# First feed-forward stage: logits and turned tiles reordered, weight splits moved, three normed tiles on ScalarE

## What was changed

- The logits of a tile are made as soon as that tile is split, ahead of the turning of the tile after next, and the wait for the whole set is gone. The low half of the gate's weights is made before the third update of x, and that of the two scales after the routing.
- The scaled tiles (r=3) are turned into four banks, 0, 1, 6 and 7, so that no turning waits for a bank; three are turned, then the first product with the signed weights is made, and then the fourth is turned.
- ScalarE's and VectorE's first split of the query weights, and the factor of the query norms, move from behind the stage into it. The second query weight's low half is made just behind the last normed tile.
- Of the four normed tiles of the second layer's first norm, three are written by ScalarE as rstd * x + shift; GpSimd makes the shift, -mean * rstd, in two multiplications around its own power. The fourth is written by VectorE as before.

```diff
...
@@ -572,11 +574,13 @@
 
 
         def turned_bank(r, t):
+            if r == 3 and t >= 2:
+                return 4 + t
             return (6 if r == 1 else 0) + t % 2
 
         def transpose_tile(pe, r, ready, base, step, t):
             pe.wait_ge(s[ready], base + (t + 1) * step)
-            if t >= 2:
+            if t >= 2 and r != 3:
                 if r:
                     pe.wait_ge(s["xt_low"], TT * (r - 1) + t - 1)
                 else:
...
@@ -754,20 +758,31 @@
             for ho in range(1, NH // NO - 1):
                 for r in range(NO):
                     oproj(ho * NO + r, r)
-            tiles_then_transposes(pe, lambda t: last_heads(ACC, t, owh, owl, 0), 2, 2 * TT)
-
-            pe.wait_ge(s["xt_low"], 2 * TT)
-            pe.wait_ge(s["w_low"], NKV * NU + 1)
-            for t in range(TT):
+            def logits(t):
+                pe.wait_ge(s["xt_low"], TT + t + 1)
+                if t == 0:
+                    pe.wait_ge(s["w_low"], NKV * NU + 1)
+                    pe.wait_ge(s["x_ready"], TT + 3)
                 tok = slice(t * P, (t + 1) * P)
                 for c in range(KC):
                     mm = split3(bank[2][:, t * E:(t + 1) * E], xTh[:, c, tok], xTl[:, c, tok], fgh[:, c, :], fgl[:, c, :], c == 0, c == KC - 1)
-            mm.then_inc(s["f_logits"], 1)
-            pe.wait_ge(s["f_fill"], FILLS)
+                mm.then_inc(s["f_logits"], 1)
+
+            for t in range(TT + 2):
+                if t < TT:
+                    last_heads(ACC, t, owh, owl, 0)
+                if t >= 4:
+                    logits(t - 4)
+                if t >= 2:
+                    transpose_tile(pe, 2, "ln_out", 2 * TT, 1, t - 2)
+            for t in range(2, TT):
+                logits(t)
+            pe.wait_ge(s["f_fill"], FILLS - 1)
             for t in range(TT):
                 mm = nc.tensor.transpose(bank[3][0:KR, t * P:(t + 1) * P], rt3[:, t, :], ident[:])
             mm.then_inc(s["f_turned"], 1)
             pe.wait_ge(s["f_rT"], 1)
+            pe.wait_ge(s["f_fill"], FILLS)
             for t in range(TT):
                 nc.tensor.matmul(bank[4 + t][:], rT[0:KR, t * P:(t + 1) * P], fs16[0:KR, 0, :], start=True, stop=True).then_inc(s["f_inscale"], 1)
 
...
@@ -777,8 +792,7 @@
                 nc.tensor.matmul(bank[2 + t % 2][:], rT[0:KR, t * P:(t + 1) * P], fs16[0:KR, 1, :], start=True, stop=True).then_inc(s["f_outscale"], 1)
             out_scale(0)
             out_scale(1)
-            transposes(pe, 3, "f_y", 0)
-            for t in range(TT):
+            def feed(t):
                 pe.wait_ge(s["xt_low"], 2 * TT + t + 1)
                 pe.wait_ge(s["f_sign"], 1)
                 tok = slice(t * P, (t + 1) * P)
...
@@ -788,6 +802,13 @@
                 mm.then_inc(s["f_out"], 1)
                 if t + 2 < TT:
                     out_scale(t + 2)
+
+            for t in range(TT - 1):
+                transpose_tile(pe, 3, "f_y", 0, 1, t)
+            feed(0)
+            transpose_tile(pe, 3, "f_y", 0, 1, TT - 1)
+            for t in range(1, TT):
+                feed(t)
 
             transposes(pe, 4, "ln_out", 3 * TT)
             pe.wait_ge(s["xt_low"], 4 * TT)
...
@@ -1319,15 +1341,24 @@
                 ve.scalar_tensor_tensor(out=x[:, t, :], in0=bank[ACC[t]][:], scalar=1.0 / (WS * PS), in1=x[:, t, :], op0=ALU.mult, op1=ALU.add).then_inc(s["x_ready"], 1)
             ve.memset(fs16[0:KR], 0.0).then_inc(s["f_fill"], 1)
             ve.memset(rt3, 0.0).then_inc(s["f_fill"], 1)
-            update_and_norm(ve, l0_update, 2, 2)
-
-            ve.wait_ge(s["w_high"], NKV * NU + 1)
-            ve.scalar_tensor_tensor(out=fgl, in0=fgw, scalar=WS, in1=fgh, op0=ALU.mult, op1=ALU.subtract).then_inc(s["w_low"], 1)
+            def l0_step(t):
+                if t == 2:
+                    ve.wait_ge(s["w_high"], NKV * NU + 1)
+                    ve.scalar_tensor_tensor(out=fgl, in0=fgw, scalar=WS, in1=fgh, op0=ALU.mult, op1=ALU.subtract).then_inc(s["w_low"], 1)
+                l0_update(t)
+            update_and_norm(ve, l0_step, 2, 2)
+
             ve.wait_ge(s["f_loaded"], 176)
-            ve.wait_ge(s["f_sign"], 4)
-            low = slice(64, 64 + E)
-            ve.scalar_tensor_tensor(out=fs16[low], in0=fscale[low], scalar=FSC, in1=fs16[low], op0=ALU.mult, op1=ALU.subtract).then_inc(s["f_fill"], 1)
-            ve.wait_ge(s["f_logits"], 1)
+            ve.tensor_tensor(wqk[:], nrm[:, 0:1], nrm[:, 1:2], ALU.mult).then_inc(s["wqk_step"], 1)
+            ve.wait_ge(s["wqk_step"], 1)
+            ve.tensor_scalar(wqk[:], wqk[:], HD ** -0.5 * QS / WS, 0.0, ALU.mult, ALU.add).then_inc(s["wqk_step"], 1)
+            ve.wait_ge(s["wqk_step"], 2)
+
+            def query_weight(n):
+                ve.wait_ge(s["q_high"], n + 1)
+                ve.scalar_tensor_tensor(out=wql[n % NQ], in0=wqr[n % NQ], scalar=WS, in1=wqh[n % NQ], op0=ALU.mult, op1=ALU.subtract).then_inc(s["q_low"], 1)
+
+            ve.wait_ge(s["f_logits"], TT)
             ve.tensor_scalar(rt, bview(2, 16, E)[:, 0:TT, :], 1.0 / WS, 0.0, ALU.mult, ALU.add).then_inc(s["f_raw"], 1)
             ve.wait_ge(s["f_raw"], 1)
             ve.tensor_reduce(rmx, rt, AX_X, ALU.max).then_inc(s["s_max"], 1)
...
@@ -1342,21 +1373,31 @@
             ve.tensor_tensor(rt, rt, over(rmx), ALU.mult).then_inc(s["s_norm"], 1)
             ve.wait_ge(s["s_norm"], NKV + 1)
             ve.tensor_scalar(rt16, rt, RS, 0.0, ALU.mult, ALU.add).then_inc(s["f_fill"], 1)
-            ve.wait_ge(s["f_fill"], 4)
+            ve.wait_ge(s["f_fill"], 3)
             ve.scalar_tensor_tensor(out=rt3[:, :, 32:32 + E], in0=rt, scalar=RS, in1=rt16, op0=ALU.mult, op1=ALU.subtract).then_inc(s["f_fill"], 1)
             ve.tensor_copy(rt3[:, :, 0:E], rt16).then_inc(s["f_fill"], 1)
             ve.tensor_copy(rt3[:, :, 64:64 + E], rt16).then_inc(s["f_fill"], 1)
+            ve.wait_ge(s["f_loaded"], 176)
+            ve.wait_ge(s["f_sign"], 4)
+            low = slice(64, 64 + E)
+            ve.scalar_tensor_tensor(out=fs16[low], in0=fscale[low], scalar=FSC, in1=fs16[low], op0=ALU.mult, op1=ALU.subtract).then_inc(s["f_fill"], 1)
             ve.wait_ge(s["f_turned"], 1)
             ve.tensor_copy(rT[0:KR, :], bank[3][0:KR, :]).then_inc(s["f_rT"], 1)
+
+            def bias(t):
+                ve.tensor_tensor(x[:, t, :], x[:, t, :], fbias, ALU.add).then_inc(s["f_bias"], 1)
+            bias(0)
             ve.wait_ge(s["transposed"], 3 * TT)
             for t in range(TT):
                 ve.wait_ge(s["f_inscale"], t + 1)
                 ve.scalar_tensor_tensor(out=xn[:, t, :], in0=bank[4 + t][:], scalar=1.0 / (RS * FSC), in1=xn[:, t, :], op0=ALU.mult, op1=ALU.mult).then_inc(s["f_y"], 1)
-            for t in range(2):
-                ve.tensor_tensor(x[:, t, :], x[:, t, :], fbias, ALU.add).then_inc(s["f_bias"], 1)
-            split_low(ve, 3)
-            for t in range(2, TT):
-                ve.tensor_tensor(x[:, t, :], x[:, t, :], fbias, ALU.add).then_inc(s["f_bias"], 1)
+            bias(1)
+            bias(2)
+            split_low_tile(ve, 3, 0)
+            split_low_tile(ve, 3, 1)
+            bias(3)
+            split_low_tile(ve, 3, 2)
+            query_weight(0)
 
             def ffn_update(t):
                 ve.wait_ge(s["f_os"], t + 1)
...
@@ -1365,17 +1406,18 @@
                 ve.wait_ge(s["f_prod"], t + 1)
                 ve.wait_ge(s["f_bias"], t + 1)
                 ve.tensor_tensor(x[:, t, :], x[:, t, :], fos[t % 2], ALU.add).then_inc(s["x_ready"], 1)
-            update_and_norm(ve, ffn_update, 3, 4)
-
-            ve.wait_ge(s["f_loaded"], 176)
-            ve.tensor_tensor(wqk[:], nrm[:, 0:1], nrm[:, 1:2], ALU.mult).then_inc(s["wqk_step"], 1)
-            ve.wait_ge(s["wqk_step"], 1)
-            ve.tensor_scalar(wqk[:], wqk[:], HD ** -0.5 * QS / WS, 0.0, ALU.mult, ALU.add).then_inc(s["wqk_step"], 1)
-            ve.wait_ge(s["wqk_step"], 2)
-
-            def query_weight(n):
-                ve.wait_ge(s["q_high"], n + 1)
-                ve.scalar_tensor_tensor(out=wql[n % NQ], in0=wqr[n % NQ], scalar=WS, in1=wqh[n % NQ], op0=ALU.mult, op1=ALU.subtract).then_inc(s["q_low"], 1)
+            for t in range(TT + 2):
+                if t < TT:
+                    ffn_update(t)
+                    norm_stats(ve, 3, t)
+                if t == 0:
+                    split_low_tile(ve, 3, TT - 1)
+                if t == TT:
+                    ve.wait_ge(s["ln_out"], 4 * TT - 1)
+                    norm_out(ve, 3, TT - 1)
+                    query_weight(1)
+                if t >= 2:
+                    split_low_tile(ve, 4, t - 2)
 
             def query_low(n):
                 h = qhead(n)
...
@@ -1826,27 +1866,45 @@
 
             act.wait_ge(s["f_loaded"], 176)
             nc.scalar.activation(fsg, fw, ACT.Sign).then_inc(s["f_sign"], 1)
+            nc.scalar.activation(fgh, fgw, ACT.Copy, scale=WS).then_inc(s["w_high"], 1)
             act.wait_ge(s["f_fill"], 1)
```

(53 more changed lines are left out.)

## The program it belongs to

```
x = x + _L0_attn_ref(_layernorm(x, axis=-1), ...)
x = x + _L0_ffn_ref(_layernorm(x, axis=-1), ...)
x = x + _L1_xattn_ref(_layernorm(x, axis=-1), ctx_4096, ...)
...
def _L0_ffn_ref(x, weight, bias, gate_w, in_channel_scale, out_channel_scale):
    xf = x.reshape(-1, H)
    router_logits = xf @ gate_w.T                      # 8 experts
    routing = jax.nn.softmax(router_logits.astype(jnp.float32), axis=1).astype(x.dtype)
    in_scale = routing @ in_channel_scale
    out_scale = routing @ out_channel_scale
    wb = ste_sign(weight)
    out = xf * in_scale @ wb.T * out_scale + bias
    return out.reshape(B, S, -1)
```

## Where the time went without the edit

| | |
|---|---|
| median of 3 runs | 1586.68 us (1585.95 to 1588.09) |
| profiled execution, its own time | 1588.76 us |
| its span | 1586.9 us |
| TensorE matmul, busy | 1502.6 us (95%) |
| VectorE, busy | 1062.2 us (67%) |
| ScalarE, busy | 903.8 us (57%) |
| GpSimd, busy | 473.3 us (30%) |

### One profiled run, no edit

The page is one execution under the profiler, slowest core; times in us unless marked ns, Lnnn a source line. Parts: engine busy times, 40 slices in busy tenths (PEclk is TensorE's granted clock), DMA queues, the critical chain, the costliest instruction groups (busy, mean ns, idle before and its releaser), DMA issues. The chain is left out here.

```text
span 1586.9 us, 28515 instructions
## 1 busy us (share of the span) xinstructions
PE 1502.6 (95%) x11384; PEld 761.5 (48%) x11384; DVE 1062.2 (67%) x1945; ACT 903.8 (57%) x1646; POOL 473.3 (30%) x360
## 2 busy tenths in 40 slices
PE   4789998987999999999999999999999999999799
PEld 1356664443444444454545454545444444555544
DVE  6788986676656766776677677767776666645522
ACT  6567764335876665666575757565656565433311
POOL 1298880002543332333232223222322222011000
PEclk9999998988999999999999999999999999999899
DMA  9745544842323333433343334333433336501032
GB/s 338 247 133 148 155 125 133 284 124 80 94 88 94 94 77 91 100 94 74 94 100 93 75 87 101 85 81 82 106 88 74 67 94 150 168 2 42 21 101 86
DMA packets 210653, 173.24 MB, mean 109 GB/s; under 512 B 145543, under 2 KB 154152, under 8 KB 208344
## 3 DMA queue, kind: packets, MB, share of 16 engines
q1 hardware_dynamic: 209224, 171.32, 39.0%
q10 hardware_dynamic: 1296, 0.09, 0.1%
HBM read 128.08 MB, written 9.73 MB: 87 GB/s over the span
## 5 line engine op out<-in xcount | busy, mean ns | idle before, releaser
L602 PE MATMUL bank<-area 128*128 128x512 f16 (+2 forms) x1664 | 483.1, 317 | 0.0
L601 PE MATMUL bank<-area 128*128 128x512 f16 (+2 forms) x1664 | 480.7, 318 | 1.5 <-DVE area L1238 1.0
L603 PE MATMUL bank<-area 128*128 128x512 f16 (+2 forms) x1664 | 481.5, 317 | 0.0
L2160 POOL TENSOR_TENSOR area<-area 128x512 f16<-128x512 f32 x128 | 148.9, 1163 | 297.0 <-ACT area L1900 297.0
L601 PEld LDWEIGHTS bank<-area 128*128 128x128 f16 (+1 forms) x1664 | 154.2, 97 | 146.1 <-issue 15.3
L603 PEld LDWEIGHTS bank<-area 128*128 128x128 f16 (+1 forms) x1664 | 154.3, 97 | 120.9
L602 PEld LDWEIGHTS bank<-area 128*128 128x128 f16 (+1 forms) x1664 | 154.4, 98 | 113.2
L1907 ACT ACTIVATE area<-bank 128x512 f16<-128x512 f32 x128 | 76.6, 598 | 219.9 <-PE bank L603 217.7
L1427 DVE SCALAR_TENSOR_TENSOR area<-bank,area 128x512 f16<-128x512 f32 x128 | 88.5, 692 | 152.8 <-ACT area L1901 152.7
L1430 DVE SCALAR_TENSOR_TENSOR area<-bank,area 128x512 f16<-128x512 f32 x128 | 88.2, 689 | 92.2 <-ACT area L1907 92.2
L1899 ACT ACTIVATE area<-bank 128x512 f16<-128x512 f32 x128 | 79.9, 624 | 91.6 <-PE bank L603 91.6
(11 more groups left out here) (228 smaller groups left out, 2792.1 us busy)
## 6 DMA issues: line engine op xcount, KB each, us to landing
area<-in_ctx SPq DMA_DIRECT2D x16, 1024.0 KB, 8.7
xn<-in_ctxT SPq DMA_DIRECT2D x16, 1024.0 KB, 4.9
area<-in_g_q SPq DMA_DIRECT2D x33, 256.0 KB, 2.9
g_pairs<-area SPq DMA_DIRECT2D x33, 256.0 KB, 2.1
Qh<-g_pairs SPq DMA_DIRECT2D x33, 256.0 KB, 2.7
area<-in_qw_q SPq DMA_DIRECT2D x32, 256.0 KB, 2.9
area<-in_scales_q SPq DMA_DIRECT2D x32, 256.0 KB, 4.2
area<-in_qw_o SPq DMA_DIRECT2D x32, 256.0 KB, 4.0
```

Of the source, the lines that this page charges most:

```text
L601: nc.tensor.matmul(ps, lh, rh, start=first, stop=False)
L602: nc.tensor.matmul(ps, lh, rl, start=False, stop=False)
L603: return nc.tensor.matmul(ps, ll, rh, start=False, stop=last)
L2160: pool.tensor_tensor(ksql[:, j, :], ksq[j % 2], ksqh[:, j, :], ALU.subtract).then_inc(s["q_sql"], 1)
```

## Forecast, written ahead of the run

One chain hopping between engines was taken to bound the stage, with TensorE saturated behind it. The terms 1.1 - 0.1 + 1.2 + 1.0 = 3.2 us gave about 1583.4 us, 8 times in 10 between 1581.2 and 1586.4.

## On the chip

New time over old: 0.9964, so close to no change.

The changed kernel took 1581.15 us (median of 20 runs, 1578.13 to 1583.68) where the kernel before took 1586.37 us (median of 20, 1582.20 to 1589.90). The ratio is 0.9964, 95% interval 0.9956 to 0.9972: faster by 4.4 to 7.0 us. The profiled execution took 1578.28 us, its span is 1576.5 us; it is among the fastest of its twenty, while the profiled one of the kernel before (1588.76 us) is among the slower of its own.

A forecast was written before the change was run, and what follows sets the result against it.

The forecast's parts named there:

- the second term of the sum: Second turning to first update: four banks remove TensorE's 0.70 us wait, one turning moves behind the first product; 1.2 us gained.
- First term: Last low half to softmax: with three tiles' logits done earlier 1.1 us goes; the scales' low half costs 0.1 us.
- Third term: Last low half to first query product: with the factor and first query weight done earlier, about 1.0 us goes.
- The norms on ScalarE: VectorE loses three writes, but the fourth scaled tile's low half and a second split replace them; counted as nothing.
- The feared delay through GpSimd: Norms: GpSimd's three dependent steps per tile could hold back ScalarE's queue and end all four tiles later; about 1590.0 us.

The follow-up runs named there:

- the second trace of the changed kernel: The changed kernel as it is, nothing altered, timed and profiled a second time beside the kernel before: 1581.48 us against 1586.67 us, ratio 0.9967.

## Looking back

### Why the forecast fell short, point by point

The forecast was 1583.4 us, 3.2 us less than the first median of the kernel before (1586.68 us), in a range from 1581.2 to 1586.4; the kernel took 1581.15 us, 5.2 us less than the kernel before, timed beside it (1586.37 us). The direction was right, the size was not.

**Main cause.** The stage between the attention's last update of x and the first query product of the second layer is one chain, and the change made it 4.49 us shorter in one trace (38.13 to 33.64 us) and 4.98 us in another (33.15 us). The largest part is the second turning: with four banks, and the first signed product ahead of the fourth turning, the first feed-forward update came 2.33 us sooner behind the routing's scales in one trace (9.89 to 7.56 us), and 2.57 us in the other (7.32 us). Putting the two banks and the old order back into the changed kernel lengthened the stage by 2.51 us, more than any other part did, and left a ratio of 0.9989 (0.9981 to 0.9998) to the kernel before, where the whole change has 0.9964 and 0.9967. That this part is the largest is a reading of the traces: the times alone don't single it out (see below).

**The step that failed: the second term of the sum, the one for the second turning.** It was put at 1.2 us: the first signed product 1.5 us sooner, less 0.3 us for the bias and a query weight on VectorE. It measured 2.33 us in the first trace: 1.79 us from the product's start, nothing lost on VectorE, and 0.54 us from a faster product. The product started 1.79 us sooner: before, it came 4.35 us behind the start of the first turning, and after, with three turnings that run on without a wait, 2.56 us. VectorE gave nothing back: the update began 0.11 us behind the end of the product's last matmul before (362.45 us) and 0.10 us behind it after (354.85 us). These two matmuls, of the kernel before and then of the changed one:

```profile
362.07 0.38 PE L787 MATMUL bank<-area,xTl 128*128 128x512 f16 x1
```

```profile
354.47 0.38 PE L801 MATMUL bank<-area,xTl 128*128 128x512 f16 x1
```

And the product itself ran faster. Its matmuls start 0.43 us apart while the granted clock is 0.50 and 0.22 us apart at 1.00; the mean from its start to the update was 0.66 before and 0.81 after, and the step from the one to the other went from 3.00 to 2.46 us, 0.54 us less. The forecast named this as possible and put no number on it. The Trainium skill, TensorE: Matmul & The Clock Gate, section "Wait — 56ns, not 53.3ns?", gives 426.7 and 215.7 ns from start to start of such matmuls at 1.2 and 2.4 GHz; the trace's 0.43 and 0.22 us agree.

Where the clock rose sooner still, VectorE did become what held the update: in the second trace of the changed kernel, with the clock at 1.00 throughout, the update came 0.35 us behind the product's end, 0.25 us later than in the first, near the loss that had been forecast.

That the earlier rise comes with the four banks and the order is borne out by both directions: in the changed kernel with the two banks and the old order put back the mean fell to 0.62, and in the kernel before with the four banks and the new order alone it was 1.00. How far ahead the clock rises differs between executions, so the 0.54 us is that of one. With the four banks and the new order alone the update gained 2.14 us only, with the clock at 1.00: two bias additions on VectorE held it until 0.75 us behind the product's end. So the change's earlier bias additions are part of the gain.

**First term, right.** Making each tile's logits as soon as it is split was put at 1.1 us, less 0.1 us for the low half of the scales. The softmax began 1.05 us sooner behind the last split, and the step from it to the scales took 0.10 us longer. With the logits made last again the stage grew by 0.91 us.

**Third term, right.** The factor of the query norms and the first query weight, which stood between the last low half and the first query product, were put at 1.0 us. The product came 0.06 us behind the last low half and not 1.12; with them put back, 1.13.

**The norms on ScalarE, nearly right.** Three normed tiles written by ScalarE were counted as nothing, because other work of VectorE takes the place of the three writes. From the first update to the last low half the time went from 15.49 to 15.32 us, 0.17 us. The writes that left VectorE are worth 0.73 us there, as the changed kernel with them back on VectorE shows (16.05 us); the low half of the fourth scaled tile, which now lies there, takes back 0.56 us, as the kernel before with the four banks and the new order alone shows (15.49 to 16.05 us). The second query weight takes nothing: with the query weights put back behind the stage it is 15.31 us, and VectorE stands idle 1.24 us ahead of the last low half in place of 0.64. The feared delay through GpSimd did not come. One tile's chain in the changed kernel's timeline:

```profile
360.64 0.19 POOL L2189 TENSOR_TENSOR nmr<-mv,negone 128x1 f32<-128x1 f32 x1 [2.09 <-DVE vare L1130]
...
360.78 0.55 POOL L2140 TENSOR_TENSOR rstd<-vare,neghalf 128x1 f32<-128x1 f32 x1
...
361.41 0.54 POOL L2193 TENSOR_TENSOR nmr<-nmr,rstd 128x1 f32<-128x1 f32 x1
...
361.99 0.81 ACT L1899 ACTIVATE xn<-x,nmr,rstd 128x512 f32<-128x512 f32 x1 [1.87 <-POOL nmr L2193]
```

From the variance's end (360.56) to the normed tile (362.80) it is 2.24 us, and ScalarE had been idle 1.87 us ahead of its write. ScalarE's write is dearer than VectorE's, 0.81 against 0.54 us, but it lies beside the chain. The Trainium skill, ScalarE: Activation LUTs, section "What ACT_TABLE_LOAD costs", gives 186 ns and 0.833 ns for each element, and 93 ns for each operand that is a column; an estimate from it for 512 elements and two columns is 799 ns, and the trace's 0.81 us agrees.

**What stays open.** The terms add up to the stage's 4.49 us in the first trace (in the second, 0.22 us of 4.98 lies ahead of the last split), but not to the whole time. The medians differ by 5.2 us twice (1586.37 to 1581.15 and 1586.67 to 1581.48 us). The intervals, 4.4 to 7.0 and 3.5 to 7.0 us, hold the stage's 4.5 and 5.0, the first of them 4.49 only at its edge. Part of the gain is given back at once: the first query products run partly at the lower clock. Until ScalarE writes the first query tile they took 5.17 us before, and 5.52 and 6.06 us after, which leaves 4.1 us in both traces; these are single executions, and the granted clock's means there were 0.72, 0.68 and 0.61. These stretches follow, with the busy time of each engine and the granted clock behind POOL's, the kernel before first, then the two executions of the changed one:

```profile
379.17:384.34 5.17, 5.17 (x18) 2.06 (x19) 1.06 (x2) 0.97 (x3) 0.00 (x0) 0.72 0.73 290
```

```profile
370.33:375.85 5.52, 5.52 (x18) 2.18 (x19) 0.54 (x1) 0.98 (x3) 0.00 (x0) 0.68 0.80 309
```

```profile
374.52:380.58 6.06, 6.06 (x18) 2.33 (x19) 0.54 (x1) 0.97 (x2) 0.00 (x0) 0.61 0.71 284
```

The ratios of the kernels with the norms, the logits or the weights put back, 0.9984, 0.9986 and 0.9990, stand 2.7 to 4.1 us above the changed kernel's 0.9964 to 0.9967, where their stages grew by 0.7 to 0.9 us. By these times each of the small parts would be worth about as much as the banks (0.9989). The first query products account for some of it with the norms and the weights, and for none with the logits: from the last update of x until ScalarE writes the first query tile it is 39.15 and 39.22 us in the changed kernel, 39.72 with the logits put back, 40.67 with the norms, 40.81 with the weights and 42.04 with the banks. The rest is not shown: these kernels were timed beside the kernel before and not beside the changed one, and behind the first query tile, on lines that the change leaves alone, single executions differ by up to 1.9 us (1200.7 us in the changed kernel's first trace, 1202.6 us before). So the order of the parts rests on the traces, one or two executions of each kernel; what each part is worth in the whole time stays open by 2 to 3 us.

### What to carry to other kernels

Where a stage is one chain of hops in front of a saturated engine, list its pieces from one anchor to the next and subtract piece by piece: two spans that differ by 10.4 us held 4.5 us of change here. When a wait of TensorE is taken out between turning and product, count the product at both clock levels, 0.43 and 0.22 us for each matmul, and give the faster one a chance in the sum. Work moved into a hole of an engine is cheap only if that engine is free again when the chain comes back: two bias additions in the wrong place held an update until 0.75 us behind the product that it waited for, where it had come 0.11 us behind.

### What was not expected of the hardware

GpSimd's instructions on 128x1 operands take different times by what VectorE does beside them. The second multiplication (half of the shift for ScalarE's norm) took 0.19 us in two of three tiles and 0.54 us in the one that began 0.20 us into VectorE's addition of x in SBUF (361.21 us), and the same tile took 0.54 or 0.55 us in four other executions; the power took 0.55 us in all tiles of that norm, but 0.78 us in three of four tiles of the norm ahead of it, where VectorE's normed write, a tensor-scalar from SBUF to SBUF, had started 0.16 us earlier. The timeline of the changed kernel there:

```profile
338.43 0.54 DVE L1134 TENSOR_SCALAR xn<-x,mv,rstd 128x512 f32<-128x512 f32 x1
...
338.59 0.78 POOL L2140 TENSOR_TENSOR rstd<-vare,neghalf 128x1 f32<-128x1 f32 x1 [2.25 <-DVE vare L1130]
```

In the kernel with the norms back on VectorE the power took 0.78 us in three tiles, where such a write ran, and 0.55 us in the one where none did. That the write is the cause was not tried by itself.
